# ScalarE makes the high part of the key weights, and VectorE the last of the first context's four low parts

### What does this kernel compute?

```python
# x (16, 64, 256), ctx_1024 (16, 1601, 256), 16 heads of width 16
def proj(X, W, b):
    return (X @ W.T + b).reshape(B, -1, 16, 16).transpose(0, 2, 1, 3)
q, k, v = proj(layernorm(x), Wq, bq), proj(ctx, Wk, bk), proj(ctx, Wv, bv)
x = x + softmax(q @ k.T / 4) @ v @ Wo.T + bo
x = x + self_attention(layernorm(x))
x = x + routed_experts(layernorm(x))
```

### Which lines change?

The high part of the key weights (a cast of 128x512 f32 to bf16) moves from VectorE to the head of ScalarE's list, with a semaphore of its own. VectorE still subtracts to get their low part. GpSimd makes three of the four pieces of `clow` of context 0, and VectorE the fourth (k = 1, columns 801 to 1600), right behind the low part of the key weights and ahead of the scaled query bias and the bf16 identity. TensorE's waits, and the counts of GpSimd's pieces, are adapted. Nothing else in any engine's list changes its place.

```diff
--- before.py
+++ after.py
@@ -388,6 +388,7 @@
         q_loaded = sem("q_loaded")
         k_stacked = [sem(f"k_stacked{hp}") for hp in range(HP)]
         clow_done = sem("clow_done")
+        wk_high, clow_dve = sem("wk_high"), sem("clow_dve")
         kv_done, kv_free, high_done = sem("kv_done"), sem("kv_free"), sem("high_done")
         m_done, m_free = sem("m_done"), sem("m_free")
         max_done, shift_ready, shift_done, shift_copied = (
@@ -570,7 +571,7 @@
                 nc.gpsimd.tensor_tensor(clow[par][:, k, a:a + n], cbuf[par][:, k, a:a + n], c_high(par, k, a, n),
                                         ALU.subtract).then_inc(clow_done, 1)
 
-            for quarter in range(4):
+            for quarter in range(3):
                 low_context(0, quarter)
 
             for r in range(3):
@@ -710,7 +711,7 @@
 
             contexts = iter([(b, quarter) for b in BATCHES[1:] for quarter in range(4)])
             chunks, folds, roots = iter(GPS_LOW), iter(range(3 + KT)), iter(range(1, TILES))
-            contexts_done, chunks_done, values = 4, 0, iter(range(KUNITS, NREAL))
+            contexts_done, chunks_done, values = 3, 0, iter(range(KUNITS, NREAL))
             tiles = {kind: iter(range(TILES)) for kind in "btrRI"}
             tiles.update(Y=iter(range(BY_SLOT, TILES)), s=iter(range(BY_SLOT)), g=iter(range(BY_SLOT)))
             for letter in program(POOL_PROGRAM):
@@ -782,9 +783,13 @@
                     pe.wait_ge(c_first, 16)
                 if b or low_quarters(u) == 4:
                     pe.wait_ge(c_loaded[par], 16 * (b // 2 + 1))
-                pe.wait_ge(clow_done, 4 * b + low_quarters(u))
+                if low_quarters(u) == 2:
+                    pe.wait_ge(clow_done, 4 * b - (b > 0) + 2)
+                else:
+                    pe.wait_ge(clow_done, 4 * b + 3)
+                    pe.wait_ge(clow_dve, 1)
                 if b == 0:
-                    pe.wait_ge(w_rdy, 2 if u < KUNITS else 4)
+                    pe.wait_ge(w_rdy, 1 if u < KUNITS else 3)
                 wait_free(pe, bank_users(b, u))
                 ps = kv_bank(b, u)
                 if u < KUNITS:
@@ -1160,6 +1165,8 @@
             act.dma_start(cst[:, :], consts).then_inc(ld_c, 16)
             act.dma_start(wq_sb[:, :, :], wqT.rearrange("(k p) n -> p k n", p=P)).then_inc(ld_wq, 16)
             act.dma_start(bcol[:, :, :], bqk).then_inc(ld_b, 16)
+            act.wait_ge(ld_wk, 16)
+            nc.scalar.copy(w_hi[0][:, :, :], w_f[0][:, :, :]).then_inc(wk_high, 1)
 
             def query_columns(b, u):
 
@@ -1389,15 +1396,21 @@
 
             def weight_parts(n):
 
-                dve.wait_ge(ld_wv if n else ld_wk, 16)
-                nc.vector.tensor_copy(w_hi[n][:, :, :], w_f[n][:, :, :]).then_inc(w_rdy, 1)
-                dve.wait_ge(w_rdy, 2 * n + 1)
+                if n:
+                    dve.wait_ge(ld_wv, 16)
+                    nc.vector.tensor_copy(w_hi[n][:, :, :], w_f[n][:, :, :]).then_inc(w_rdy, 1)
+                    dve.wait_ge(w_rdy, 2)
+                else:
+                    dve.wait_ge(wk_high, 1)
                 nc.vector.tensor_tensor(w_lo[n][:, :, :], w_f[n][:, :, :], w_hi[n][:, :, :], ALU.subtract)\
                     .then_inc(w_rdy, 1)
 
             query_moments(0)
             query_variance(0)
             weight_parts(0)
+            dve.wait_ge(c_loaded[0], 16)
+            nc.vector.tensor_tensor(clow[0][:, 1, SPLIT:SK], cbuf[0][:, 1, SPLIT:SK], c_high(0, 1, SPLIT, SK - SPLIT),
+                                    ALU.subtract).then_inc(clow_dve, 1)
             dve.wait_ge(ld_b, 16)
             nc.vector.tensor_scalar_mul(bq4[:, :], bcol[:, 0, :], DH ** -0.5).then_inc(bq4_rdy, 1)
             dve.wait_ge(ld_c, 16)
```

### What does the profiler show before the change?

How to read it: one execution, slowest core, us unless ns; L and a number is a source line. 1 busy time by engine, 2 the same in 40 slices (tenths; PEclk the granted TensorE clock), 3 DMA queues, 4 the chain that set the end, 5 groups by cost and what they waited for, 6 DMA issues and landing times.

```text
span 715.7 us, 21609 instructions
## 1 busy us (share of the span) xinstructions
PE 684.4 (96%) x8681; PEld 511.2 (71%) x8681; DVE 546.1 (76%) x1135; ACT 450.0 (63%) x884; POOL 559.5 (78%) x378
## 2 busy tenths in 40 slices
PE   5889999999999999999999999999999998898898
PEld 2647776868776878687868786868686886666673
DVE  5598778868877887788768776887686986758757
ACT  2546766767666767676766666666666775655740
POOL 7996998899698969896989698869885797714122
PEclk9999999999999999999999999999999997999999
DMA  9586154544654454444444545454544330000223
GB/s 315 134 232 180 25 129 142 117 134 102 216 129 149 96 154 107 140 108 150 109 150 100 153 107 149 100 153 106 150 94 115 84 118 1 2 1 23 60 75 96
DMA packets 45434, 84.20 MB, mean 118 GB/s; under 512 B 8492, under 2 KB 28244, under 8 KB 45332
## 3 DMA queue, kind: packets, MB, share of 16 engines
q1 hardware_dynamic: 43720, 80.13, 40.9%
q0 software_dynamic: 912, 2.14, 1.0%
q10 hardware_dynamic: 704, 0.55, 0.3%
HBM read 36.89 MB, written 6.55 MB: 61 GB/s over the span
## 4 chain that ended last, share of the span: by engine, by line
PE 87%; DVE 5%; POOL 2%; issue 2%; ACT 1%; DMA 1%; SPq 1%; DVEq 0%; ACTq 0%; POOLq 0%
PE ps_kv L805 18%; PE ps_kv L796 17%; PE ps_score L856 12%; PE ps_front L828 12%; PE ps_out L880 11%; PE ps_score L904 2%; PE ps_kv L904 2%; PE ps_front L904 2%; PE ps_out L896 1%; PE ps_front L837 1%; DVE maxes L1486 1%; POOL clow L570 1%; DVE klow L1469 1%; PE ps_kv L771 1%; PE ps_front L890 1%
## 5 line engine op out<-in xcount | busy, mean ns | idle before, releaser
L627 POOL TENSOR_TENSOR plow<-prob 128x1024 bf16<-128x1024 f32 (+1 forms) x201 | 377.4, 1897 | 61.1 <-ACT prob L1224 58.6
L1486 DVE TENSOR_REDUCE maxes<-ps_front 128x1 f32<-128x512 f32 (+1 forms) x416 | 267.6, 664 | 68.2 <-PE ps_front L828 66.4
L1224 ACT ACTIVATE prob<-ps_score 128x512 f32<-128x512 f32 (+1 forms) x416 | 231.4, 596 | 47.4 <-PE ps_out L880 23.3
L856 PE MATMUL ps_score<-qstack,kstack 98*128 98x128 bf16 (+1 forms) x1664 | 141.5, 220 | 0.7 <-ACT prob L1224 0.4
L856 PEld LDWEIGHTS ps_score<-qstack,kstack 98*128 98x128 bf16 (+1 forms) x1664 | 111.9, 99 | 37.8 <-ACT prob L1224 1.5
L828 PE MATMUL ps_front<-kstack,qstack 96*128 96x512 bf16 (+1 forms) x512 | 135.5, 333 | 1.4 <-DMA kstack<-khigh 0.9
L880 PE MATMUL ps_out<-vstack,prob 128*128 128x65 bf16 (+1 forms) x1664 | 112.7, 194 | 0.6 <-DVE plow L1456 0.5
L1202 ACT ACTIVATE khigh<-ps_kv,bcol 128x512 bf16<-128x512 f32 (+1 forms) x123 | 72.9, 594 | 61.2 <-PE ps_kv L796 60.3
L805 PE MATMUL ps_kv<-w_hi,cbuf 128*128 128x256 bf16 (+1 forms) x402 | 109.9, 273 | 0.3 <-DVE vstack L1476 0.3
L805 PE MATMUL ps_kv<-w_hi,clow 128*128 128x256 bf16 (+1 forms) x402 | 109.7, 273 | 0.0
L805 PE MATMUL ps_kv<-w_lo,cbuf 128*128 128x256 bf16 (+1 forms) x402 | 109.7, 273 | 0.0
(11 more groups left out here) (288 smaller groups left out, 869.4 us busy)
## 6 DMA issues: line engine op xcount, KB each, us to landing
kstack<-khigh SPq DMA_DIRECT2D x256, 100.1 KB, 2.2
cbuf<-in_ctxT SPq DMA_DIRECT2D x15, 1601.0 KB, 7.1
kstack<-klow SPq DMA_DIRECT2D x128, 100.1 KB, 2.2
qstack<-q_blocks SPq DMA_DIRECT2D x48, 64.0 KB, 2.4
q_blocks<-qbd SPq DMA_DIRECT2D x16, 128.0 KB, 2.0
cbuf<-in_weT SPq DMA_DIRECT2D x2, 1024.0 KB, 7.2
slot_x<-att_all SPq DMA_DIRECT2D x1, 1024.0 KB, 10.7
vstack<-slot_x SPq DMA_DIRECT2D x4, 256.0 KB, 4.4
```

Of the source, the lines that this page charges most:

```text
L627: nc.gpsimd.tensor_tensor(plow[slot][0:n, :], prob[slot][0:n, :], p_high(slot, 0, HP * P)[0:n], ALU.subtract).then_inc(plow_gps, 1)
L856: mm = nc.tensor.matmul(ps_score[0:nn, h % NSB, j * P:(j + 1) * P], kstack[par][0:98, hp, n0:n0 + nn], qstack[par][0:98, q_at(hp), :], sta ...
L1224: nc.scalar.activation(prob[slot][0:nn, e * 512:e * 512 + 512], ps_score[0:nn, h % NSB, :], ACT.Exp)\
L1486: nc.vector.reduce_max(maxes[:, hp:hp + len(unit), n], ps[:, 0:len(unit) * nn].rearrange("p (h k) -> p h k", k=nn), AX.X).then_inc(m_free, 1)
```

### How long did it take before?

| | before |
|---|---|
| median of 3 runs | 718.02 us (717.4 to 719.07) |
| the profiled execution | span 715.7 us |
| PE busy | 684.4 us, 96% |
| PEld (weight load) busy | 511.2 us, 71% |
| DVE (VectorE) busy | 546.1 us, 76% |
| ACT (ScalarE) busy | 450.0 us, 63% |
| POOL (GpSimd) busy | 559.5 us, 78% |
| chain that ended last, by engine | PE 87%, DVE 5%, POOL 2%, issue 2%, ACT 1%, DMA 1% |
| stretch 0 to 15 us, busy | PE 6.20, DVE 7.80, ACT 3.08, POOL 10.74; DMA share 0.91 |
| stretch 15 to 45 us, busy | PE 25.24, DVE 22.28, ACT 14.33, POOL 28.39; DMA share 0.63 |

### Faster or slower?

The edit hardly moved the run time (-0.41%).

The changed kernel takes 715.11 us (median of 21 executions, 714.2 to 716.11); the kernel before, beside it on the same chip, 717.0 us (21 executions, 715.61 to 721.0). The ratio is 0.9959, interval 0.9947 to 0.9972: faster by 0.41%, some 2.9 us. The single times say more than the medians: those of the changed kernel lie within 2 us, those of before within 5.4 us.

The account below looks back on a forecast made before the run. Behind the first 25 us the prediction took TensorE, busy 96% of the span, as the bound. GpSimd's 1.66 us less 0.3 to 0.8 for stacking the keys gave about 1.2 us: 716.8 us, range 715.3 to 718.8.

Parts of the forecast that it names:

- TensorE's idle time ahead of the second tile's query: Head, before tile 1's query: TensorE sits idle 2.28 us until GpSimd's normalisation is done; the query would come at 20.85.
- one part less makes GpSimd's chain 1.66 us shorter: Head, GpSimd: with three parts of clow, everything behind them, to tile 1's normalisation, comes 1.66 us earlier.
- GpSimd's shorter chain is what counts: Head: GpSimd runs without a gap to tile 1's normalisation at 20.51; TensorE waits for it, so 1.66 us is gained.
- the stacking of the keys takes 0.3 to 0.8 us of it: Before the first front: keys, chained to query blocks' way through DRAM, land near 27.2, wanted at 26.9; costs 0.3 to 0.8.
- what the head gives is carried to the end as it is: Behind the first 25 us: TensorE is busy 96%, every engine follows, so the head's gain or loss reaches the end unchanged.
- The way to the other side: Head: VectorE's subtraction crawls beside GpSimd's, query blocks leave over 2 us later, time 719.5 us; slower by over 0.2%: 0.12.

### Why was the prediction wrong?

The forecast was 716.8 us, 1.2 us faster, in a range of 715.3 to 718.8, with chances of 0.40 for faster by over 0.2% and 0.48 for within 0.2%. The time is 715.11 us, 0.41% faster: outside the range, and on a side that was not the likeliest.

**The main cause.** TensorE loses less time to its 1.2 GHz level. The mean granted clock of the changed kernel's 21 executions is 0.9953; of 58 executions of the kernel before it is 0.990. At half the rate a clock of c means 2 x (1 - c) of the span at the lower level: some 6.7 us against 14.3 us, behind the clock's first rise near 14 us. Half of the 7.6 us saved comes back where TensorE is the limit, 3.8 us at most, and 2.9 were measured. At an equal mean clock the two kernels nearly agree: at 0.995 the changed kernel took 715.3 us on average (12 executions) and the kernel before 715.8 us (7).

**The place of a stretch counts, not only its length.** A second trace of the changed kernel had a mean clock of 0.990, with half-clock stretches near 93 and 591 us, and took only 714.6 us. The kernel before had the same two stretches in a trace of 718.0 us, and a third near 636 us, which alone cost 1.6 us. Set against that trace, the changed kernel's two end 2.9 and 3.05 us earlier, and 1.6 us of each arise at this place. Some of the rest is not clock at all: 0.3 us at 631 us and 0.3 us between 660 and 680 us arise at the full clock in all three, and in the second of the changed kernel's traces 0.35 us in the head and 0.5 us between 135 and 200 us. Within the kernel before alone an execution of 715.63 us and one of 720.73 us part mainly where their clocks differ.

**One of these stretches is tied to the shorter wait.** The forecast took TensorE's idle time ahead of the second tile's query as time to be shortened (2.28 us before, 0.74 after). It is also what can let the clock fall: in one of three traces of the kernel before the clock was at half level from 24.0 to 27.4 us, and the first front then came at 29.89 us instead of 28.4 to 28.5. So it was in three of four variants with a GpSimd chain as long or longer and the idle time left open, one trace each. In the two traces of the changed kernel, in one with VectorE's part but not the cast (0.75 us idle), and in one of the kernel before with the idle time filled by matmuls that do no work (0.32 us), it wasn't: 4 of 7 against none of 4. That supports a fall behind idle time, and so few traces don't prove it. The page "TensorE: Matmul & The Clock Gate" of the Trainium skill, Part 1, says that "the default state is throttled, and activity releases the throttle". The fall behind idle time agrees. The same part says that the chip's look at activity runs free of the kernel's start. That agrees too, since three executions of one program had their late stretches start at 591.5, 595.2 and 597.4 us. In the trace that had it, the stretch in the head left 1.1 us at 578 us. How often it falls in the timed executions isn't known, so its share of the 2.9 us stays open.

**The executions above 720 us go with the cast, and no run says why.** They are 19 of 79 of the kernel before; without them their mean is 717.3 instead of 718.1 us, so their absence is worth about 0.8 us of the mean. The three kernels whose ScalarE makes the high part of the key weights had none in 45 executions: the change itself, the cast moved alone (highest 719.01 us), and the change with GpSimd's fourth part made again (highest 719.39 us). The last two had the half-clock stretch in the head in their traces, so it isn't that stretch that makes these times. With VectorE's part but without the cast, one of 12 took 720.14 us. The half-clock stretch near 636 us shows the same split: it was in none of four traces with the cast and in five of seven without. And in all eleven traces ScalarE sat idle before the same copy near 631 us for 0.58 us with the cast and 0.86 us without, though no instruction there was changed. The cast alone left the median where it was (717.95 us, ratio 0.9986), so it isn't the gain by itself. With the idle time filled, the kernel before had no time above 718.72 us in 12 executions either, without the cast.

**What stays open.** Why the changed head leaves the late part at better places of the clock wasn't settled. Raised at 3.9 us instead of 14.7 by extra matmuls, the clock left the late stretches in its trace, and the time, where they were (ratio 0.9985, interval 0.9963 to 1.0008), but it had fallen again by 10.8 us and rose for good at 14.2 us, so whether the time of the lasting rise matters is untested.

**Step: one part less makes GpSimd's chain 1.66 us shorter.** Right in kind, too large. The forecast had the second tile's query 1.66 us earlier. It came 1.28 us earlier, of which 0.3 is a load of the latent rows that landed earlier in that execution. Three parts took 5.67 us, 1.89 each, not 1.66, so that GpSimd's chain itself is only 0.96 us shorter than with four in 6.63 us. One of them took 2.26 us where VectorE worked beside it, another 1.52. The page "SBUF — State Buffer" of the Trainium skill, Terms, has VectorE and GpSimd share a pair of ports, held for the full instruction by one while the other blocks. The lengths of the parts, 2.26 and 1.52 us, fit it.

**Step: GpSimd's shorter chain is what counts.** It is needed, but not sufficient. With GpSimd made to compute the fourth part as well, so that its chain was as long as before, and all else as in the change, the gain was gone (716.8 us, ratio 0.9991, interval 0.9973 to 1.0009). A part made twice in the kernel before cost 1.7 us (ratio 1.0024). But with the shorter chain and without the cast little was gained (717.04 us, ratio 0.9982, interval 0.9963 to 1.0001).

**Step: the stacking of the keys takes 0.3 to 0.8 us of it.** The mechanism was right and the size too small: where the clock did not fall it took all of it. The query blocks were back from DRAM at 23.06 and 22.46 us instead of 22.0 and 22.2, and the first front waited for the stacked keys 1.29 and 0.87 us. The forecast put the last of the keys in place at 27.2 us, 2.6 us behind the issue at 24.61 of the third transfer (and 2.2 us to landing would have given 26.8); in the changed kernel's traces the front began 3.0 and 3.1 us behind that issue. The fronts came at 28.71 and 28.16 us against 28.54 and 28.43: on average no earlier. By the forecast's own sum, corrected, the change would have been worth nothing.

**Step: what the head gives is carried to the end as it is.** This is the step that failed. Offsets made in the head were roughly there at 578 us (2.0 us of 1.9 with the cast alone, 0.9 of 1.4 in the 720.73 us execution of before, both against before's first trace), but behind that the clock moves the end by more than the change's own terms: 1.6 us at 636 us alone. The forecast had no term for the clock, though before's granted clock was 0.89 from 90 to 105 us, 0.72 from 585 to 600 and 0.89 from 630 to 645. The runs showed in its place a mean clock of 0.9953 instead of 0.990, and 2.9 us.

**The way to the other side, that VectorE's subtraction crawls beside GpSimd's.** It didn't: it took 1.56 us, behind low weights that ended at 9.16 us instead of 11.13, with the cast on ScalarE. The query blocks left 0.3 us later than before, not 2. Each half of the change alone was worth no more than its error (cast 0.9986, part 0.9982, each give or take 0.0019).

### What carries over to other kernels?

Read the granted clock of a kernel that is bound by TensorE before you sum up a saving, and compare single executions: here the kernel before spread over 5.4 us in 21 of them at a mean clock of about 0.990, and that is a term of its own, larger than a 1.3 us step in the head. An idle time of TensorE in a stretch that it limits can cost twice, once as waiting and once more as matmuls at half the rate behind it, in a part of the executions; a change that shortens it can be worth more than the wait. A mean clock doesn't give a time by itself: at 0.990 the changed kernel took 714.6 us once, and the kernel before 716.1 to 719.4 us. And one trace of each kernel does not tell such a thing: here three traces of the same program were 715.6, 718.0 and 720.7 us.

### What was not expected of the hardware?

The half-clock stretches came at other times in each execution of the same program, and their price depended on the place: near 93 us one cost 1.0 us, of which 0.7 was made up by 135 us; near 636 us one cost 1.6 us that stayed. Whether a stretch falls is a near thing: the kernel before kept the full clock behind 2.28 us and 2.17 us of idle time in two traces and lost it behind 2.26 us in the third. In the two that kept it the clock had risen at 14.7 and 14.9 us, in the third at 13.7; in the other traces with the stretch it had risen between 13.2 and 14.2 us. One with the idle time open and a rise at 14.2 us kept it, so this isn't the whole rule.
